# VectorE's MLP steps: statistics ahead of turning, steps written out; MLP-0 gates fetched in pairs of groups

### Which function is being tuned?

```python
# layer 0: every (1, D) shift/scale/gate comes from silu(cond) @ Wt + bt
h = layernorm(x, g1, be1) * (1 + scale_msa) + shift_msa
x = x + gate_msa * attention16heads(h)
h = layernorm(x, g2, be2) * (1 + scale_mlp) + shift_mlp
x = x + gate_mlp * (gelu(h @ W1 + b1) @ W2 + b2)          # "MLP-0", phase 1 of the kernel
# layer 1: scale and shift of film() come from cond @ w + b
h = film(rmsnorm(x, norm1_w), cond, film1_w, film1_b)
x = x + attention1head(h) @ proj_w + proj_b
h = film(rmsnorm(x, norm2_w), cond, film2_w, film2_b)
x = x + gelu(h @ mlp_w1 + b1) @ mlp_w2 + b2               # "MLP-1", phase 3 of the kernel
```

### What was edited?

In both MLP phases VectorE's step takes the statistics of group g+3, and waits for them, before it turns the rows of group g+2 and not after. In MLP-0 seven of VectorE's steps are written out after step 0 (before: steps 2 to 5 were in a loop). The gates of MLP-0 are fetched for two groups with one set of four transfers (4 KB per partition) where each group had its own set (2 KB per partition); GpSimd waits on the count for the pair. The first pair is fetched where the first group was, the second at the end of attention 0, the third and fourth behind the first and third exchange of MLP-0.

```diff
             def spread_gates1(n):
                 wait(sp, gates_in[1], 16 * TB * n)
+                tiles = slice(2 * TG * n, 2 * TG * (n + 1))
                 for b in range(TB):
-                    sp.dma_start(gate[L * b:L * (b + 1), 1, x_group(n), :].rearrange("p t d -> p (t d)"),
-                                 gates_d[b, 1, x_group(n), :].rearrange("t d -> (t d)").unsqueeze(0)
-                                 .broadcast_to([L, GN])).then_inc(gates_in[1], 16)
+                    sp.dma_start(gate[L * b:L * (b + 1), 1, tiles, :].rearrange("p t d -> p (t d)"),
+                                 gates_d[b, 1, tiles, :].rearrange("t d -> (t d)").unsqueeze(0)
+                                 .broadcast_to([L, 2 * GN])).then_inc(gates_in[1], 16)
 
             spread_gates1(0)
-            sp.wait_ge(pv_done, 2 * NG - 1)
+            sp.wait_ge(pv_done, 2 * NG)
             spread_gates1(1)
-            sp.wait_ge(pv_done, 2 * NG)
-            spread_gates1(2)
...
             for n in range(7):
                 exchange(NG + 3 + n, 1)
-                if n < NG - 3:
-                    spread_gates1(n + 3)
+                if n in (0, 2):
+                    spread_gates1(2 + n // 2)
...
                     if phase == 1:
-                        pool.wait_ge(gates_in[1], 16 * TB * g)
+                        pool.wait_ge(gates_in[1], 8 * TB * (g + p))
                         add_gated(1, g - 1)
...
-                    if not first and (phase == 1 or g < 6):
-                        turn_rows(gg + 2, p, phase)
                     if phase == 1 or g < 5:
                         row_stats(gg + 3)
                         dve.wait_ge(stats_done, gg + 4 - skipped)
+                    if not first and (phase == 1 or g < 6):
+                        turn_rows(gg + 2, p, phase)
                     if not (isinstance(g, int) and g < 2) and (phase == 1 or g < 7):
                         modulate_turned(gg + 1, 1 - p, phase)
...
-            group_steps(dve, mlp(1), first=2, turns=2)
+            group_steps(dve, mlp(1), turns=0)
```

### What does the profiler show before the change?

The page is one execution under the profiler, slowest core; times in us unless marked ns, Lnnn a source line. Parts: engine busy times, 40 slices in busy tenths (PEclk is TensorE's granted clock), DMA queues, the critical chain, the costliest instruction groups (busy, mean ns, idle before and its releaser), DMA issues.

```text
span 244.2 us, 10157 instructions
## 1 busy us (share of the span) xinstructions
PE 231.7 (95%) x3871; PEld 173.1 (71%) x3871; DVE 167.5 (69%) x519; ACT 158.7 (65%) x396; POOL 153.9 (63%) x173
## 2 busy tenths in 40 slices
PE   5899899999999999799999999989999999999995
PEld 5785577877877876487765677855774766677775
DVE  7799788989989999257545566469998455553102
ACT  5379877877778657935664355998978665554340
POOL 4385765775955958666667566999994545553410
PEclk9999999999999999999999999999999999999999
DMA  6943334334246451424343332000000134343112
GB/s 181 337 138 104 104 114 129 112 110 141 95 130 197 115 167 61 132 69 134 102 125 90 110 97 75 23 3 5 0 3 3 43 105 130 114 129 99 30 46 86
DMA packets 26813, 24.33 MB, mean 100 GB/s; under 512 B 3104, under 2 KB 20256, under 8 KB 26784
## 3 DMA queue, kind: packets, MB, share of 16 engines
q1 hardware_dynamic: 25920, 21.70, 29.1%
q10 hardware_dynamic: 864, 2.24, 2.8%
HBM read 14.63 MB, written 7.73 MB: 92 GB/s over the span
## 4 chain that ended last, share of the span: by engine, by line
PE 63%; DVE 8%; issue 8%; ACT 8%; POOL 5%; DMA 3%; SPq 2%; ACTq 1%; DVEq 1%; POOLq 0%
PE y_trio L1349 11%; PE pair L1137 6%; PE bank L1215 4%; PE pair L1185 4%; ACT xhat L890 3%; PE bank L1137 3%; PE y_trio L1197 3%; PE y_trio L1137 3%; PE y_trio L1236 3%; POOL rstd L385 3%; PE bank L1105 3%; PE pair L1152 3%; PE bank L1144 3%; PE pair L1364 3%; DVE stats L576 2%
## 5 line engine op out<-in xcount | busy, mean ns | idle before, releaser
L1349 PEld LDWEIGHTS y_trio<-W,Kx 128*128 128x128 f32 x496 | 57.7, 192 | 6.4 <-issue 6.4
L890 ACT ACTIVATE xhat<-X,shift,rstd 128x128 f32 (+1 forms) x88 | 36.9, 484 | 38.0 <-POOL shift L387 38.0
L1349 PE MATMUL y_trio<-W,Kx 128*128 128x128 f32 x496 | 58.1, 275 | 0.0
L398 POOL TENSOR_TENSOR h<-hA,B 128x512 f32<-128x512 f32 x31 | 32.5, 1047 | 30.2 <-DVE hA L619 24.7
L385 POOL TENSOR_TENSOR rstd<-v_sb,minus_half 128x4 f32<-128x4 f32 x24 | 24.5, 1020 | 13.9 <-DVE v_sb L596 8.0
L1137 PE MATMUL pair<-h,W 128*128 128x512 f32 x62 | 29.4, 592 | 0.0
L406 POOL TENSOR_TENSOR Ss<-Sc,smax 128x512 f32<-128x512 f32 x16 | 16.8, 1049 | 17.8 <-DVE smax L648 17.8
L613 DVE STREAM_TRANSPOSE xT<-xhat 128x512 f32<-128x512 f32 x12 | 8.5, 711 | 26.3 <-ACT xhat L890 26.3
L421 POOL TENSOR_TENSOR yG<-yG,gate 128x512 f32<-128x512 f32 x16 | 20.3, 1270 | 5.6 <-DVE yG L630 3.7
L423 POOL TENSOR_TENSOR X<-X,yG 128x512 f32 (+1 forms) x16 | 20.7, 1295 | 2.2 <-POOL yG L421 1.8
L1137 PEld LDWEIGHTS pair<-h,W 128*128 128x128 f32 x62 | 11.5, 190 | 13.4 <-issue 13.4
(11 more groups left out here) (171 smaller groups left out, 504.2 us busy)
## 6 DMA issues: line engine op xcount, KB each, us to landing
turned_scratch<-xT SPq DMA_DIRECT2D x12, 256.0 KB, 2.0
hTs<-turned_scratch SPq DMA_DIRECT2D x48, 64.0 KB, 2.0
values_scratch<-Vs SPq DMA_DIRECT2D x8, 288.0 KB, 2.2
Vx<-values_scratch SPq DMA_DIRECT2D x32, 72.0 KB
gate<-gates_scratch SPq DMA_DIRECT2D x8, 256.0 KB
gate<-gates_scratch SPq DMA_DIRECT2D x32, 64.0 KB, 2.1
out<-X SPq DMA_DIRECT2D x7, 256.0 KB, 2.3
Kx<-Ks SPq DMA_DIRECT2D x24, 64.0 KB, 2.3
```

Of the source, the lines that this page charges most:

```text
L398: pool.tensor_tensor(by_seq(h[:, p, :]), by_seq(hA[:, p, :]), B[:, seqs(gg)].unsqueeze(2).broadcast_to([P, GB, L]), ALU.add).then_inc(h_re ...
L890: last = act.activation(to, from_, ACT.Identity, bias=shift[:, p, t:t + 1], scale=rstd[:, p, t:t + 1])
L1349: last = pe.matmul(y[t // 2][:, P * t:P * (t + 1)], gT[:, p, n, P * t:P * (t + 1)], w(f"W2_{phase // 2}", n), start=(n == 0), stop=(n == N ...
```

### How long did it take before?

| | before |
|---|---|
| median of 3 runs | 246.54 us (246.4 to 246.68) |
| profiled execution | 246.01 us, span 244.2 us |
| PE busy in the span | 231.7 us (95%) |
| DVE, ACT, POOL busy | 167.5, 158.7, 153.9 us |
| granted TensorE clock | 0.999 of full |

### Faster or slower?

About level: a run takes 0.41% less time than it did.

| | before | after |
|---|---|---|
| median | 246.40 us (17 runs, 245.73 to 247.84) | 245.38 us (17 runs, 244.33 to 246.41) |
| profiled execution | 246.01 us, span 244.2 us | 245.19 us, span 243.4 us |
| DVE busy in the span | 167.5 us | 170.6 us |
| MLP-0, first up-product of step 1 to that of step 6 ("the stage" below) | 36.45 us | 35.03 us |

The change makes the kernel faster by 0.41%: the ratio to the kernel before is 0.9959, 95% interval 0.9947 to 0.9971, or 0.7 to 1.3 us. In a second comparison, with other runs of both kernels (the last of the first four experiments), it was 0.9938, interval 0.9918 to 0.9958.

A forecast was written before the change was run, and what follows sets the result against it. The prediction took a 7.66 us ring through VectorE to bound MLP-0's steps, with TensorE's 7.0 us next. It summed 246.5 - 1.3 - 0.4 = 244.8 us, range 243.8 to 246.2.

The forecast's parts named there:

- The pace of MLP-0: MLP-0 steps: VectorE's loop sets 7.54 to 7.63 us, TensorE alone needs 7.0; five steps fall from 36.45 to about 35.1.
- the ring: MLP-0: inverse root, normalisation, turn, statistics, modulation, aggregation, next inverse root; 7.66 us, setting the steps.
- The ring without the statistics: MLP-0: with statistics moved ahead of the turn, 7.66 - 1.1 = 6.6 us, under TensorE's 7.0; gain 1.3 us.
- Only the order counts, writing out gives nothing: MLP-0: moving the statistics gives the 1.3 us; written-out steps lie off this path and give nothing by themselves.
- The 1.1 us that it priced for the statistics: MLP-0: time between the end of the turn and modulation, 126.71 to 127.80, to be taken out of each step.
- Another 0.4 us at the start of attention 1: End of MLP-0: last inverse root comes 1.1 us earlier against TensorE, attention 1 starts behind it; estimated gain 0.4 us.
- Nothing from the gates and MLP-1: Fewer gate transfers give nothing by themselves; in MLP-1 TensorE already sets the pace, so nothing is added.
- the exchange through DRAM would come late and eat the gain: MLP-0: modulation waits 0.3 us in each of six steps, total 247.1 us; chance of slower 0.04.
- The sum: Whole kernel: 246.5 - 1.3 (MLP-0) - 0.4 (attention 1) = 244.8 us.

The follow-up runs named there:

- the last of the first four experiments: The whole change run once more against the kernel before, beside three kernels with parts of it: 244.87 us, ratio 0.9938 (0.9918 to 0.9958).

### Why the direction was right, and which steps of the prediction were not

**The pace of MLP-0: right.** The prediction said that a ring through VectorE (inverse root on GpSimd, normalisation on ScalarE, turn, statistics, modulation and aggregation on VectorE, inverse root again) set the loop's steps at 7.5 to 7.7 us, and that TensorE alone needs 7.0. After the change five steps of MLP-0 (from TensorE's first up-product of step 1 to that of step 6) took 35.03 us, 7.01 each, TensorE's products one behind the other; before they took 36.45. This is the main cause of the measured outcome: the ring no longer holds TensorE up, 1.42 us where 1.3 was forecast. The ring without the statistics was forecast at 6.6 us. With the order changed alone one turn of it took 6.61 us, and the next ones 7.02 and 6.99, held at TensorE's pace. Two further passes of statistics per step show that it is the ring: ahead of the turn they left the steps at 7.01 us once the first two were over (245.88 us in all), behind the turn they made them 7.6 to 7.8 us after a first one of 8.43 (249.91 us).

**Only the order counts, writing out gives nothing: wrong.** With the order changed alone these five steps took 35.04 us and the kernel 245.02; with VectorE's steps written out alone 35.03 us and 244.85, against 246.24 for the kernel before, measured beside them. Each part alone gives the whole gain and together they give it once, since both shorten the same ring and TensorE's 7.0 us is what is left. Written out alone the ring is only just short enough: its turns took 7.03, 7.14, 7.03, 6.93 and 6.83 us, the first three carried by a lead of 0.7 to 0.9 us that GpSimd's h had over TensorE; whether this would hold over more steps is not shown. What the prediction missed stood in the trace of before: from turn to variance the same instructions take 4.17 us in the loop's last step and 3.60 us in the written-out step behind it (0.36 us of this is VectorE's loop, 0.20 GpSimd's, which the change leaves in place), and the ring with the old order took 6.92 us from one inverse root at 137.82 to the next at 144.74. The 1.1 us that it priced for the statistics holds 0.34 us of such a gap beside 0.83 us of work. The prediction spoke of one ring of 7.66 us and never asked why the last steps, in the same order, were already at 7.0.

**Another 0.4 us at the start of attention 1: wrong, it gave less than 0.1.** The prediction saw that ScalarE waits for the last inverse root of MLP-0 and took it that attention 1 begins behind it. That root did come 2.14 us earlier in the trace (149.43 us for 151.57), 1.27 us earlier against TensorE, which began its step 6 0.87 us earlier. But from the first up-product of MLP-0's step 6 to that of MLP-1's step 0 it took 39.37 us after the change and 39.34 before. ScalarE's first exponentials of attention 1 came 0.94 us earlier, hardly more than TensorE's 0.87. The timeline before the change (line 1057) and after it (lines 629 and 1056):

```profile
158.14 1.28 ACT L1057 ACT_TABLE_LOAD   x1
159.44 0.26 ACT L1057 ACTIVATE bank<-y_trio,bias 128x32 f32<-128x32 f32 x1
...
156.59 0.69 DVE L629 TENSOR_TENSOR yG<-y_trio,row 128x512 f32<-128x512 f32 x1 [2.38 <-PE y_trio L1348]
...
158.50 0.26 ACT L1056 ACTIVATE bank<-y_trio,bias 128x32 f32<-128x32 f32 x1 [1.22 <-DVE bias L721]
```

After the change ScalarE is idle 1.22 us before them, since it needs a bias from VectorE's maxima over TensorE's scores. VectorE takes the maxima behind its last update of MLP-0, and that update waits 2.38 us for TensorE's last down-product, behind which the scores stand as well. Before the change the chain that ended last went through ScalarE's own work, but its table load ended at 159.42 and the bias was there at 159.33, so ScalarE was not even 0.1 us late; taking that away only uncovered TensorE. A wait of ScalarE's was counted as a gain without looking at what its next work waits for.

**Nothing from the gates and MLP-1: right for MLP-1, not contradicted for the gates.** With the gates again fetched for one group at a time the other two parts gave 244.47 us, and the whole change measured beside it 244.87 us; the intervals of the two ratios (0.9902 to 0.9954, 0.9918 to 0.9958) overlap, so a small cost of the pairs stays open. From MLP-1's first up-product to that of its last step it took 46.81 us before and 46.80 after. The prediction feared that the exchange through DRAM would come late and eat the gain. It did come late, and VectorE waited for it 0.94 and 0.59 us in two early steps, but TensorE had no idle time in these five steps (busy 35.03 of 35.03 us).

**The sum.** Forecast was a gain of 1.7 us. Measured were 1.0 (0.7 to 1.3, a ratio of 0.9959) in the first comparison and 1.5 (1.0 to 2.0, a ratio of 0.9938) in a second one of the same two kernels. The second median, 244.87 us, lies beside the 244.8 forecast by luck, as it has no 0.4 us from attention 1 in it. Without that term the forecast is 1.3, and the five steps gave 1.42. The rest of the difference is not settled: 1.42 us is a ratio of 0.9942, inside the second interval and just outside the first. The way up to MLP-0 varies by up to 1.6 us between single traces, so the total of one trace pair (0.8 us) says less than the stage in it.

### What carries over to other kernels?

Where one engine's steps are held by a ring over several others, find the ring's instructions, and move out of it what has its inputs early; the time that can be won ends at the next engine's pace, and two edits that both bring the ring to that pace are worth one. Compare the looped steps with the written-out steps of the same function in the same trace, for every engine of the ring, before giving a price of zero to writing out. And before counting an earlier arrival at the next stage as a gain, name what the engine waits for there next.

### What did the runs show of the hardware?

The modulation on VectorE (two inputs in SBUF) takes 0.69 us alone. In the order of the change it follows the turn at once and falls beside GpSimd's addition to X: it began at 132.79 and took 1.47 us, while GpSimd worked from 132.43 to 133.70; it ended 0.56 us past GpSimd's end. In the same way the small `sqm` operation takes 0.22 us with GpSimd idle (step 1 of the kernel before) and 0.82 us in step 6, where it ends at 144.39, beside GpSimd's h that ran from 143.33 to 144.37:

```profile
106.85 0.22 DVE L592 SCALAR_TENSOR_TENSOR sqm<-mv,kind 128x4 f32<-128x4 f32 x1
...
143.33 1.04 POOL L398 TENSOR_TENSOR h<-hA,B 128x512 f32<-128x512 f32 x1 [1.32 <-DVE hA L619]
...
143.57 0.82 DVE L592 SCALAR_TENSOR_TENSOR sqm<-mv,kind 128x4 f32<-128x4 f32 x1
```

VectorE's busy time of the span grew from 167.5 to 170.6 us with the same 519 instructions; the twelve modulations of this kind in the span went from 8.3 to 11.5 us together. So part of what the statistics freed in the ring was taken by this wait, at no cost under TensorE's pace. The Trainium skill, "SBUF — State Buffer", section "Who interferes with whom", says that a VectorE instruction with two SBUF inputs contends with a GpSimd instruction that reads SBUF, and that the port pair they share is an exclusive lock. These rows agree: the instruction that began second ended 0.56 and 0.02 us after the first.
